# Edge stage of a two-layer graph network: output maps on transposed, unplaced sums, one wide placing product, weight products side by side

## The chip, the core and the metric

One core of a Trainium2 chip runs the whole program. The metric is the device time of one execution in microseconds; the engines are TensorE (PE, its weight loads PEld), VectorE (DVE), ScalarE (ACT), GpSimd (POOL) and SyncE (SP), each with its own instruction queue, tied by semaphores.

## What is computed

Two layers on 6250 nodes with 512 features and 100000 edges sorted by receiver. The first layer averages neighbour rows, and is not touched here. The second, whose edge part is the edge stage, is this (cut):

```python
tpw = h @ W_mlp4 / sqrt(64)                 # h: hidden values of an edge, made earlier
w1, w2, w3, w4 = split(tpw, 4, axis=-1)     # 128 each
s0, s1 = x0[sender], x1[sender]             # 128 and 128 x 3 features of the sender
y0, y1 = edge_attrs[:, 0:1], edge_attrs[:, 1:4]
p1 = w1 * s0 * y0
p2 = (w2 * s0)[:, :, None] * y1[:, None, :]
p3 = w3[:, :, None] * s1 * y0[:, None, :]
p4 = w4 * einsum('eum,em->eu', s1, y1) / sqrt(3)
msg0 = segment_sum(concatenate([p1, p4], -1), receiver)
msg1 = segment_sum(concatenate([p2, p3], 1), receiver)
out = concatenate([msg0 @ W_out0, msg1 @ W_out1], -1) / scale     # added to x
```

## The kernel before

The program runs its stages one after the other with a barrier between: layer norm and table, the first layer's edges, its nodes, the up maps, and from about 1540 us the edge stage, which ends with a short general pass for groups that don't fit the usual pattern (ten units in this data).

The edge stage goes over 196 steps of 512 edges (`d_step` on TensorE and VectorE, `step_d` on GpSimd, `inputs_d` on SyncE), four tiles of 128 edges in each; two steps make a pair, and a pair is added to one window of 128 output rows. GpSimd gathers the senders' rows four steps ahead, one indirect transfer per tile (L501). For a step:

- TensorE makes the edge weights of the next step (`edge_weights`, L1277): one product per tile, its 64 input rows in the lower or upper half of the array, 512 columns into PSUM bank 0, 1, 2 or 3. A tile's product waits until VectorE has read that bank for the step before.
- VectorE makes for each tile a selection of 32 columns, receiver equal to column times each of four edge attributes (L1055), and multiplies weights and sender rows (`products`, L1065 and L1068).
- TensorE sums by receiver (`sum_sides`, L1288 and L1298): each tile has a side of 32 output partitions, that is 32 columns of the array, so four tiles run beside one another. Banks 4 and 5 hold the sums of a pair.

For a pair, one step later: ScalarE copies banks 4 and 5 (`copy_sums`, L802 and L805). TensorE multiplies each of the eight 128-column blocks with a place matrix (`place_sums`, L1327), which transposes the block and moves its rows to their place in the window at once, into banks 6 and 7. ScalarE copies these (L810). TensorE applies the output maps (`output_maps`, L1345): eight products, the sums stationary, 128 columns of the map moving. ScalarE copies the result (L815 and L816), GpSimd adds it to the output in memory (`add_window`, L517), 9 steps behind its gathers (`ADD_LAG`). VectorE makes the place matrix (L1089).

The order on TensorE is written out by hand: in each step the weight products of tiles 0 and 1, then `place_sums` (first step of a pair) or `output_maps` (second step), then the weight products of tiles 2 and 3, then `sum_sides`.

Of the kernel before, what the change touches and what calls it, by code (L numbers as in the profile page):

```python
# [31 lines left out]
NW = NG // 2  # L32
B_SLOTS, B_LAG = 4, 5
D_SLOTS = 4
ADD_LAG = 9
SIDES = 4
SIDE = P // SIDES
DEAD = -1.0e6
# [5 lines left out]
def gnn_kernel(nc, x, src_g, dst_rows, dst_cols, attr_cols, feat_g, w_self, w_neigh, b_self, gamma, beta,  # L44
# [11 lines left out]
    with ExitStack() as ctx:  # L56
        def sb(name, shape, dt=F32):
            return ctx.enter_context(nc.sbuf_tensor(name, shape, dt))

        def sem(name):  # L60
            return ctx.enter_context(nc.semaphore(name))

        def carve(arena, sizes):

            views, at = [], 0
            for shape in sizes:
# [4 lines left out]
                if len(shape) == 3:  # L71
# [70 lines left out]
        h2T_t, up_t = carve(rows_in_work.rearrange("p a b -> p (a b)"), [(2, D), (2, D)])  # L142

        (prod, sel_any, h3_in, sum_sb, sumT_sb, o_sb, attr, w4_sb, wout_sb, rel_d, rel_x, dst_d, start_d, place, at_w,
         start_w) = carve(
            big, [(2 * TJ, 8 * MUL), (TJ, 4, P), (D_SLOTS, HALF), (8 * MUL,), (8 * MUL,), (2, D), (NG * TJ * 4,),
                  (D,), (4, MUL), (NG * TJ,), (NG * TJ,), (NG * TJ,), (NG * 2,), (2, P), (NW,), (NG,)])
# [13 lines left out]
        need_i = sb("need_i", [P, 1], I32)  # L161
        meta_t = sb("meta_t", [GP, 3, 2], I32)
        lane = sb("lane", [P, 1])


        psum = ctx.enter_context(nc.psum_tensor("psum", [P, 8, D], F32))
# [28 lines left out]
        def hold(eng):  # L195

            eng.sem_inc(s_held, 1)
# [96 lines left out]
        class EdgeSemsD:  # L294

            def __init__(self, name, slots):
                self.slots = slots
                self.bufs = min(2, slots)
                self.hidden_in = [sem(f"{name}_hidden_in{s}") for s in range(slots)]
                self.idx_in = [sem(f"{name}_idx_in{s}") for s in range(slots)]  # L300
                self.rows_in = [sem(f"{name}_rows_in{s}") for s in range(slots)]
                self.relw = sem(f"{name}_rel_window")
                self.weights = sem(f"{name}_edge_weights")
                self.prod = sem(f"{name}_products")
                self.sum_x = sem(f"{name}_first_sums")
                self.tile = [sem(f"{name}_side_summed{a}") for a in range(SIDES)]
                self.place = sem(f"{name}_place_made")
# [9 lines left out]
        dm = EdgeSemsD("d", D_SLOTS)  # L317
        dx = EdgeSemsD("dx", 1)
        s_dw = sem("d_weights_in")
        s_attr = sem("d_edge_attributes_in")  # L320
        s_dst_d = sem("d_dst_columns_in")
# [142 lines left out]
        def _(pool):  # L464
# [43 lines left out]
            def add_window(x_, target, stage, g, s, k, first=False):  # L508

                row = window_row(g)  # L510
                pool.wait_ge(x_.staged, k + 1 + x_.bufs)
                if first:
                    hold(pool)
                else:
                    pool.wait_ge(x_.added, k * 16)
                    pool.sem_inc(x_.stage_free, 1)  # L516
# [51 lines left out]
            pool.sem_inc(dm.stage_free, dm.bufs)  # L568

            def step_d(i, s):  # L570

# [41 lines left out]
        def _(act):  # L613
# [178 lines left out]
            for x_ in (dm, dx):  # L792
                act.sem_inc(x_.x_copied, 1)
                act.sem_inc(x_.y_copied, 1)
                act.sem_inc(x_.T_copied, 1)
                act.sem_inc(x_.staged, x_.bufs)

            def copy_sums(x_, w, per_pair):

# [12 lines left out]
            def copy_o(x_, w, s):  # L812
                act.wait_ge(x_.o, w + 2)
                act.wait_ge(x_.stage_free, w + 1)
                nc.scalar.activation(o_sb[:, s, 0:MUL], psum[:, 6, 0:MUL], ACT.Copy)  # L815
# [4 lines left out]
            def pair_d(w, s):  # L820
                copy_sums(dm, w, 2)
                copy_T(dm, w)
                copy_o(dm, w, s)

            with act.Fori(0, NW // 2) as i:
                for s in range(2):
                    pair_d(i * 2 + s, s)
            barrier(act, 4)

            def general_d(x_, g, w, k):  # L830
                copy_sums(x_, k, 1)
                copy_T(x_, k)
                copy_o(x_, k, 0)
            general_pass(act, dx, general_d)


        @block.vector
        def _(dve):
# [235 lines left out]
            def d_step(i, s, first=False):  # L1074

                k = i * D_SLOTS + s
                for j in range(TJ):
                    col = k * TJ + j
                    dve.wait_ge(dm.tile[j], k + 1)
                    select_y(sel_y[:, s % 2 * TJ + j, :, :], rel_d[:, bass.ds(col, 1)], attr[:, bass.ds(col * 4, 4)],  # L1080
                             SIDE)
                    if j == 0:
                        dve.wait_ge(dm.rows_in[s], (i + 1) * 16 * TJ)
                    products(dm, s, k, j)
                if s % 2 == 1:
                    w = i * 2 + s // 2
                    if not first:
                        dve.wait_ge(dm.T, w)
                    nc.vector.tensor_scalar(place[:, s // 2, :], iota_n[:, :], at_w[:, bass.ds(w, 1)], None,  # L1089
                                            ALU.is_equal).then_inc(dm.place, 1)  # L1090

            for s in range(D_SLOTS):
                d_step(0, s, first=True)
            with dve.Fori(1, NG // D_SLOTS) as i:
                for s in range(D_SLOTS):
                    d_step(i, s)
            barrier(dve, 4)

            def general_d(x_, g, w, k):
# [14 lines left out]
        def _(pe):  # L1114
# [148 lines left out]
            for x_ in (dm, dx):  # L1263
                for a in range(SIDES):
                    pe.sem_inc(x_.tile[a], x_.bufs)
                pe.sem_inc(x_.T, 1)
                pe.sem_inc(x_.o, 1)

            def edge_weights(x_, i, s, k, i2):

# [49 lines left out]
            def place_sums(x_, w, s2):  # L1320

                pe.wait_ge(x_.x_copied, w + 2)
                pe.wait_ge(x_.y_copied, w + 2)
                pe.wait_ge(x_.staged, w + x_.bufs)
                pe.wait_ge(x_.place, w + 1)
# [3 lines left out]
                last.then_inc(x_.T, 1)  # L1329

            def transpose_sum(x_, w):
                pe.wait_ge(x_.x_copied, w + 2)
# [17 lines left out]
            def d_step(i, s, known=None):  # L1350

                k = i * D_SLOTS + s
                i1, s1 = (i, s + 1) if s + 1 < D_SLOTS else (i + 1, 0)
                w = i * 2 + s // 2
                for i2 in range(2):
                    if known is None or known + 1 < NG:
                        edge_weights(dm, i1, s1, k + 1, i2)
                    if i2 == 0 and (known is None or known >= 2):
                        if s % 2 == 0:
                            place_sums(dm, w - 1, 1 - s // 2)  # L1360
                        else:
# [5 lines left out]
            for s in range(D_SLOTS):  # L1367
                d_step(0, s, known=s)
            with pe.Fori(1, NG // D_SLOTS - 1) as i:
# [4 lines left out]
            place_sums(dm, NW - 1, 1)  # L1374
            output_maps(dm, NW - 1)
            barrier(pe, 4)

            def general_d(x_, g, w, k):
# [67 lines left out]
```

## Time and profile before

| | us |
|---|---|
| median of 3 runs (3056.71 to 3065.71) | 3060.15 |
| profiled execution, its own time | 3061.97 |
| its span, first to last instruction | 3060.3 |
| TensorE busy | 2716.2 |
| VectorE busy | 1939.1 |
| GpSimd busy | 1830.1 |
| ScalarE busy | 1237.7 |

The profile is of one execution. A row of a timeline gives the start in the span, the time from the start of the first to the end of the last instruction in it, engine, line, operation, output and input, shapes and count; a bracket gives the idle time before it and what ended it. TensorE instructions are pipelined, so the time that one costs is read from the start of one to the start of the next, not from its length. A product of FP32 shows as two instructions (two passes), a transpose as one.

### The profile page before, as it was taken

To read this page: it belongs to the slowest core of one execution; us is meant where nothing else is said; L and a number is where in the kernel's file an instruction comes from. 1 tells how busy PE (TensorE), PEld (TensorE's weight loads), DVE (VectorE), ACT (ScalarE), POOL (GpSimd) and SP (SyncE) were. 2 spreads that over 40 slices of the span, in tenths; PEclk is the share of its full clock that TensorE was granted. 3 is DMA by queue.
4 is the path that set the end of the run, shared out by engine and by line. 5 is a ranking of instruction groups with operands and counts; after the bars stand their busy time and mean duration, and the time that the engine had idled before them with its cause. 6 is when DMAs were issued, how large, how long until landed. Compare 5 with 4: busy or idle time off the path is not lost.

```text
span 3060.3 us, 68206 instructions
## 1 busy us (share of the span) xinstructions
PE 2716.2 (89%) x18312; PEld 1440.4 (47%) x18313; DVE 1939.1 (63%) x4638; ACT 1237.7 (40%) x3291; POOL 1830.1 (60%) x1891
## 2 busy tenths in 40 slices
PE   6992989988898888888869999999999999997676
PEld 3441444444444444445735555555555555554444
DVE  4551001123345567778279999999999999996333
ACT  3440666666666666665512222222222222222111
POOL 1112777777777777774056666666666666663221
PEclk9996998999999999999979999999999999999798
DMA  7772888899999999998377777787777777774322
GB/s 227 249 250 62 232 239 243 243 254 261 264 258 274 274 280 281 275 293 247 139 215 207 205 206 206 203 208 205 206 205 206 206 205 205 205 206 111 72 62 58
DMA packets 336806, 646.39 MB, mean 211 GB/s; under 512 B 101268, under 2 KB 157285, under 8 KB 336648
## 3 DMA queue, kind: packets, MB, share of 16 engines
q0 software_dynamic: 163456, 491.98, 59.4%
q1 hardware_dynamic: 106680, 111.87, 12.2%
q10 hardware_dynamic: 66640, 42.18, 4.5%
q8 instruction: 14, 0.23, 0.0%
q14 instruction: 16, 0.13, 0.0%
HBM read 500.52 MB, written 145.31 MB: 211 GB/s over the span
## 4 chain that ended last, share of the span: by engine, by line
PE 60%; issue 11%; DMA 7%; DVE 7%; POOL 7%; ACT 5%; ACTq 1%; POOLq 1%; DVEq 0%; SPq 0%
PE psum L1277 15%; PE psum L1298 8%; PE psum L1345 7%; PE psum L1288 6%; PE psum L1327 6%; PE psum L1205 4%; PE psum L1191 3%; DMA rows_alone<-table,src_idx 3%; POOL rows_alone L501 3%; PE psum L1162 3%; POOL work L501 3%; PE psum L1179 2%; PE psum L1316 2%; PE psum L1310 1%; DMA work<-table,src_idx 1%
## 5 line engine op out<-in xcount | busy, mean ns | idle before, releaser
L501 POOL DMA_INDIRECT rows_alone<-table,src_idx x832 | 816.9, 982 | 575.8 <-issue 327.1
L501 POOL DMA_INDIRECT work<-table,src_idx x784 | 769.4, 981 | 312.6 <-issue 217.2
L1277 PE MATMUL psum<-big 64*128 64x512 f32 x1648 | 481.7, 661 | 73.5 <-DMA big<-hidden 36.9
L1068 DVE TENSOR_TENSOR big<-psum,rows_alone 128x768 f32<-128x768 f32 x432 | 408.7, 946 | 0.0
L1205 PE MATMUL psum<-net 128*128 128x256 f32 (+1 forms) x1176 | 369.7, 437 | 12.5 <-DMA net<-in_feat_g 11.5
L1068 DVE TENSOR_TENSOR big<-psum,work 128x768 f32<-128x768 f32 x392 | 370.9, 946 | 0.0
L982 DVE TENSOR_SCALAR deg<-late 128x1 f32<-128x1 f32 x49 | 7.3, 150 | 526.5 <-DMA late<-acc 526.5
L1298 PE MATMUL psum<-big 128*32 128x256 f32 x4704 | 289.9, 379 | 0.0
L1055 DVE SCALAR_TENSOR_TENSOR big<-iota_n,big 128x128 f32<-128x128 f32 x784 | 269.3, 344 | 10.5 <-DMA big<-in_attr_cols 10.5
L1205 PEld LDWEIGHTS psum<-net 128*128 128x128 f32 (+1 forms) x1176 | 200.9, 197 | 133.3 <-issue 117.0
L815 ACT ACTIVATE big<-psum 128x128 f32<-128x128 f32 x108 | 30.0, 278 | 576.3 <-POOLq L516 530.9
L1345 PEld LDWEIGHTS psum<-big 128*128 128x128 f32 x1728 | 202.4, 193 | 88.0 <-issue 73.2
L1065 DVE TENSOR_TENSOR big<-psum,rows_alone 128x256 f32<-128x256 f32 x432 | 181.1, 419 | 95.3 <-PE psum L1277 79.8
L1298 PEld LDWEIGHTS psum<-big 128*32 128x32 f32 x4704 | 153.0, 110 | 185.5 <-issue 118.2
L1345 PE MATMUL psum<-big 128*128 128x128 f32 x1728 | 223.1, 283 | 12.2 <-ACT big L810 12.2
L702 ACT ACTIVATE net<-psum 128x256 f32<-128x256 f32 x588 | 186.7, 372 | 113.6 <-PE psum L1205 110.7
L1277 PEld LDWEIGHTS psum<-big 64*128 64x128 f32 x1648 | 134.2, 191 | 191.3 <-issue 145.9
L1179 PE MATMUL psum<-sums_sb,pick 128*128 128x512 f32 x392 | 221.8, 650 | 0.0
L1327 PEld LDWEIGHTS psum<-big 128*128 128x128 f32 x1568 | 182.4, 191 | 74.9 <-issue 74.9
L666 ACT ACTIVATE apart<-iota_n,away_t 128x32 f32<-128x32 f32 x784 | 187.7, 310 | 68.6 <-issue 63.3
L1288 PE MATMUL psum<-big 128*32 128x512 f32 x1568 | 209.7, 607 | 0.0
L810 ACT ACTIVATE big<-psum 128x1024 f32<-128x1024 f32 x108 | 110.7, 1025 | 231.6 <-PE psum L1327 219.6
(162 smaller groups left out, 3709.4 us busy)
## 6 DMA issues: line engine op xcount, KB each, us to landing
out<-big POOLq DMA_DIRECT2D x109, 256.0 KB, 4.1
big<-hidden SPq DMA_DIRECT2D x206, 128.0 KB, 2.0
acc<-work POOLq DMA_DIRECT2D x100, 256.5 KB, 4.4
hidden<-net ACTq DMA_DIRECT2D x98, 256.0 KB
rows_alone<-table,src_idx POOLq DMA_INDIRECT x832, 3.6
acc<-late POOLq DMA_DIRECT2D x50, 256.5 KB, 3.3
late<-acc SPq DMA_DIRECT2D x49, 256.5 KB
work<-in_x SPq DMA_DIRECT2D x49, 256.0 KB, 3.2
```

Source lines behind the costliest of these rows:

```text
L501: nc.gpsimd.indirect_dma_start(rows[s][:, j * D:(j + 1) * D], None, table, bass.IndirectOffsetOnAxis(ap=src_idx[s][:, j:j + 1], axis=0)).t ...
L666: nc.scalar.activation(apart[:, a * SIDE:(a + 1) * SIDE], iota_n[:, 0:SIDE], ACT.Abs, bias=away_t[:, bass.ds(k * TJ + a, 1)])
L702: nc.scalar.activation(to, psum[:, 5 + n, 0:HALF], ACT.Silu, scale=scales[n]).then_inc(net_silu[n], 1)
L1055: nc.vector.scalar_tensor_tensor(to, iota_n[:, 0:n].unsqueeze(1).to_broadcast([P, 4, n]), rel_of, y.unsqueeze(2).to_broadcast([P, 4, n]), ...
L1068: nc.vector.tensor_tensor(u.rearrange("p (a m c) -> p a m c", a=2, m=4)[:, :, 1:4, :], w[:, 2 * MUL:].rearrange("p (a c) -> p a c", a=2).u ...
L1179: last = nc.tensor.matmul(psum[:, 3, :], pick[:, s, P:], sums_sb[:, s % 2, 0:D], start=not final, stop=final, skip_group_check=True)
L1205: nc.tensor.matmul(psum[:, 5 + n, 0:HALF], w, h, start=True, stop=True).then_inc(net_layer[n], 1)
L1277: nc.tensor.matmul(psum[:, 2 * i2 + a, :], h3_in[part, s, i2 * P:(i2 + 1) * P], w4_sb[part, :], start=True, stop=True).then_inc(x_.weights, 1)
L1288: done = nc.tensor.matmul(psum[side, 4, :], sel_y[:, b, 0, :], prod[:, b, 0:D], start=first, stop=final, skip_group_check=True)
L1298: done = nc.tensor.matmul(to, sel_y[:, b, 1 + m, :], u, start=first and m == 0, stop=final and m == 2, skip_group_check=True)
L1327: last = nc.tensor.matmul(psum[:, 6 + c // 4, (c % 4) * P:(c % 4 + 1) * P], sum_sb[:, c * P:(c + 1) * P], place[:, s2, :], start=True, sto ...
L1345: last = nc.tensor.matmul(psum[:, 6, m * MUL:(m + 1) * MUL], sumT_sb[:, at * P:(at + 1) * P], wout_sb[:, 2 * min(m, 1) + c, :], start=(c = ...
```

## The change

Sums are no longer placed while they are transposed. TensorE transposes the eight blocks with the identity (`sides_transposed`), applies the maps with the map as the stationary operand, so that the three vector components go through as one product of 384 columns (`side_maps`), transposes the four blocks of the result back (`side_outputs`), and places all 512 columns with one product (`place_outputs`). ScalarE gets two more copies of 512 columns per pair. The weight products of all four tiles stand together, ahead of the rest of a step. VectorE makes one match (128 elements) and one selection product (512 elements) per step in place of four selections. The adds run 11 steps behind the gathers; the first two rounds of each loop are written out. Cut to its core (`...` marks what is left out):

```diff
-ADD_LAG = 9
+ADD_LAG = 11
...
             def add_window(x_, target, stage, g, s, k, first=False):
-                pool.wait_ge(x_.staged, k + 1 + x_.bufs)
+                pool.wait_ge(x_.staged, k + 1)
...
+            def copy_T_main(w):
+                act.wait_ge(dm.T, w + 2)
+                nc.scalar.activation(sumT_sb, flat[:, 6 * D:8 * D], ACT.Copy).then_inc(dm.T_copied, 1)
+            def copy_oT(w):
+                act.wait_ge(d_oT, w + 1)
+                nc.scalar.activation(oT_sb, psum[:, 6, :], ACT.Copy).then_inc(d_oT_copied, 1)
+            def copy_side_o(w):
+                act.wait_ge(d_side, w + 1)
+                nc.scalar.activation(side_o, psum[:, 7, :], ACT.Copy).then_inc(d_side_copied, 1)
+            def copy_o_main(w, s, first=False):
+                act.wait_ge(dm.o, w + 1)
+                if not first:
+                    act.wait_ge(dm.added, (w - 1) * 16)
+                copy_o(dm, w, s)
             def pair_d(w, s, known=None):
                 copy_sums(dm, w, 2)
-                copy_T(dm, w)
-                copy_o(dm, w, s)
+                if known is None or known >= 2:
+                    copy_o_main(w - 2, s, first=known is not None and known < 4)
+                copy_T_main(w)
+                if known is None or known >= 1:
+                    copy_side_o(w - 1)
+                copy_oT(w)
...
+            def matches(k):
+                nc.vector.tensor_tensor(match[:, :, :], iota_n[:, 0:SIDE].unsqueeze(1).to_broadcast([P, TJ, SIDE]),
+                                        rel_d[:, bass.ds(k * TJ, TJ)].unsqueeze(2).to_broadcast([P, TJ, SIDE]),
+                                        ALU.is_equal).then_inc(d_match, 1)
+            def selections_y(k, s):
+                for a in range(SIDES):
+                    dve.wait_ge(dm.tile[a], k + 1)
+                dve.wait_ge(d_match, k + 1)
+                nc.vector.tensor_tensor(
+                    sel_y[:, s % 2 * TJ:s % 2 * TJ + TJ, :, :],
+                    match[:, :, :].unsqueeze(2).to_broadcast([P, TJ, 4, SIDE]),
+                    attr[:, bass.ds(k * TJ * 4, TJ * 4)].rearrange("p (j c) -> p j c", c=4).unsqueeze(3)
+                    .to_broadcast([P, TJ, 4, SIDE]), ALU.mult)
...
                 k = i * D_SLOTS + s
+                selections_y(k, s)
+                dve.wait_ge(dm.rows_in[s], (i + 1) * 16 * TJ)
                 for j in range(TJ):
-                    col = k * TJ + j
-                    dve.wait_ge(dm.tile[j], k + 1)
-                    select_y(sel_y[:, s % 2 * TJ + j, :, :], rel_d[:, bass.ds(col, 1)], attr[:, bass.ds(col * 4, 4)],
-                             SIDE)
...
                     products(dm, s, k, j)
+                    if j == 1 and not last:
+                        dve.wait_ge(dm.prod, k * TJ + 1 + TJ * dm.slots)
+                        matches(k + 1)
...
-                for c in range(8):
-                    last = nc.tensor.matmul(psum[:, 6 + c // 4, (c % 4) * P:(c % 4 + 1) * P],
-                                            sum_sb[:, c * P:(c + 1) * P], place[:, s2, :], start=True, stop=True)
+            def sides_transposed(w, first=False):
+                pe.wait_ge(dm.x_copied, w + 2)
+                pe.wait_ge(dm.y_copied, w + 2)
+                if not first:
+                    pe.wait_ge(dm.staged, w - 1)
+                    pe.wait_ge(d_side_copied, w - 1)
+                for c in range(8):
+                    last = nc.tensor.transpose(psum[:, 6 + c // 4, (c % 4) * P:(c % 4 + 1) * P],
+                                               sum_sb[:, c * P:(c + 1) * P], ident[:, :])
+                last.then_inc(dm.T, 1)
+            def side_maps(w):
+                pe.wait_ge(dm.T_copied, w + 2)
+                for m, c, at, n in ((0, 0, 0, 1), (0, 1, 7, 1), (1, 0, 4, 3), (1, 1, 1, 3)):
+                    last = nc.tensor.matmul(psum[:, 6, m * P:(m + n) * P], wout_sb[:, 2 * m + c, :],
+                                            sumT_sb[:, at * P:(at + n) * P], start=(c == 0), stop=(c == 1),
+                                            skip_group_check=True)
+                last.then_inc(d_oT, 1)
+            def side_outputs(w, alone=False):
+                pe.wait_ge(d_oT_copied, w + 1)
...
+                for m in range(4):
+                    last = nc.tensor.transpose(psum[:, 7, m * P:(m + 1) * P], oT_sb[:, m * P:(m + 1) * P], ident[:, :])
+                last.then_inc(d_side, 1)
+            def place_outputs(w, s2, alone=False):
+                pe.wait_ge(d_side_copied, w + 1)
+                pe.wait_ge(d_place, w + 1)
...
+                nc.tensor.matmul(psum[:, 6, :], place[:, s2, :], side_o, start=True, stop=True).then_inc(dm.o, 1)
...
                 for i2 in range(2):
                     if known is None or known + 1 < NG:
                         edge_weights(dm, i1, s1, k + 1, i2)
-                    if i2 == 0 and (known is None or known >= 2):
-                        if s % 2 == 0:
-                            place_sums(dm, w - 1, 1 - s // 2)
-                        else:
-                            output_maps(dm, w - 1)
+                w_known = None if known is None else known // 2
+                if s % 2 == 0:
+                    if w_known is None or w_known >= 1:
+                        sides_transposed(w - 1, first=w_known is not None and w_known < 3)
+                else:
+                    if w_known is None or w_known >= 2:
+                        side_outputs(w - 2)
+                    if w_known is None or w_known >= 1:
+                        side_maps(w - 1)
                 sum_sides(dm, s, k, w, first=(s % 2 == 0), final=(s % 2 == 1))
+                if s % 2 == 1 and (w_known is None or w_known >= 2):
+                    place_outputs(w - 2, s // 2)
```

## Rows read from the trace of the kernel before

**Rows 1.** The page's first part: busy time of the engines, share of the span.
```profile
PE 2716.2 (89%) x18312; PEld 1440.4 (47%) x18313; DVE 1939.1 (63%) x4638; ACT 1237.7 (40%) x3291; POOL 1830.1 (60%) x1891
```
**Rows 2.** Busy time by stretch; columns: stretch, length, engines, granted clock, DMA share, GB/s.
```profile
2000.00:2100.00 100.00, 100.00 (x885) 53.50 (x878) 95.63 (x196) 23.73 (x39) 68.30 (x71) 1.00 0.79 205
```
**Rows 3.** Order of time on TensorE, one pair of steps in the edge stage.
```profile
2200.72 2.05 PE L1327 MATMUL psum<-big 128*128 128x128 f32 x16
2202.70 1.13 PE L1277 MATMUL psum<-big 64*128 64x512 f32 x4
2203.76 1.06 PE L1288 MATMUL psum<-big 128*32 128x512 f32 x8
2204.64 1.48 PE L1298 MATMUL psum<-big 128*32 128x256 f32 x24
2206.05 1.13 PE L1277 MATMUL psum<-big 64*128 64x512 f32 x4
2207.11 2.05 PE L1345 MATMUL psum<-big 128*128 128x128 f32 x16
2209.09 1.13 PE L1277 MATMUL psum<-big 64*128 64x512 f32 x4
...
2213.50 0.38 PE L1327 MATMUL psum<-big 128*128 128x128 f32 x1
```
**Rows 4.** Order of time on VectorE: one tile, and the start of a step.
```profile
2202.02 0.34 DVE L1055 SCALAR_TENSOR_TENSOR big<-iota_n,big 128x128 f32<-128x128 f32 x1
2202.28 0.42 DVE L1065 TENSOR_TENSOR big<-psum,rows_alone 128x256 f32<-128x256 f32 x1
2202.62 0.94 DVE L1068 TENSOR_TENSOR big<-psum,rows_alone 128x768 f32<-128x768 f32 x1
2203.48 0.34 DVE L1055 SCALAR_TENSOR_TENSOR big<-iota_n,big 128x128 f32<-128x128 f32 x1
...
2213.60 0.42 DVE L1065 TENSOR_TENSOR big<-psum,work 128x256 f32<-128x256 f32 x1 [0.34 <-PE psum L1277]
```
**Rows 5.** Order of time on TensorE in the second step, which has no maps yet.
```profile
1569.15 1.99 PE L1277 MATMUL psum<-big 64*128 64x512 f32 x8
1571.06 1.07 PE L1288 MATMUL psum<-big 128*32 128x512 f32 x8
```
**Rows 6.** General pass: order of time on TensorE; L1336's lengths (ns, min/median/max).
```profile
2853.74 1.46 PE L1316 MATMUL psum<-big 128*128 128x256 f32 x6
...
2855.04 1.02 PE L1310 MATMUL psum<-big 128*128 128x512 f32 x2
...
2884.55 1.06 PE L1336 MATMUL psum<-ident,big 128*128 128x128 f32 x8 [0.82 <-issue]
...
L1336 PE MATMUL psum<-ident,big x80: 272/273/300, 2858.2 to 3046.8; 128*128 128x128 f32 x80
```
**Rows 7.** First layer's edges: a full-array segment between two of other shapes.
```profile
607.86 3.70 PE L1191 MATMUL psum<-work 128*128 128x512 f32 x8
611.50 1.75 PE L1205 MATMUL psum<-net 16*128 16x256 f32 x6
```
**Rows 8.** Start of the edge stage on VectorE: a tensor-tensor of two SBUF operands.
```profile
1542.12 0.97 DVE L1034 TENSOR_TENSOR big<-big,rel 128x784 f32<-128x784 f32 x1
```
**Rows 9.** General pass: four weight products together, and VectorE's first product behind them.
```profile
3014.15 1.99 PE L1277 MATMUL psum<-big 64*128 64x512 f32 x8
...
3015.31 0.42 DVE L1065 TENSOR_TENSOR big<-psum,rows_alone 128x256 f32<-128x256 f32 x1 [2.71 <-PE psum L1277]
```
**Rows 10.** End of the last step: last sums, ScalarE copies, last add.
```profile
2809.65 1.48 PE L1298 MATMUL psum<-big 128*32 128x256 f32 x24
...
2811.36 0.60 ACT L805 ACTIVATE big<-psum 128x512 f32<-128x512 f32 x1 [0.79 <-PE psum L1298]
...
2814.12 1.02 ACT L810 ACTIVATE big<-psum 128x1024 f32<-128x1024 f32 x1 [2.16 <-PE psum L1327]
...
2818.86 0.86 POOL L517 DMA_DIRECT2D out<-big  x1 [7.50 <-ACT big L816]
```

More of the change, by code:

```diff
@@ L163, in gnn_kernel @@
         lane = sb("lane", [P, 1])
+        match = sb("match", [P, TJ, SIDE])
         psum = ctx.enter_context(nc.psum_tensor("psum", [P, 8, D], F32))
@@ L795, in _ @@
                 act.sem_inc(x_.T_copied, 1)
-                act.sem_inc(x_.staged, x_.bufs)
+            act.sem_inc(dx.staged, 1)
             def copy_sums(x_, w, per_pair):
@@ L832, in general_d @@
                 copy_T(x_, k)
+                wait_o(x_, k)
                 copy_o(x_, k, 0)
@@ L1076, in d_step, with place_of @@
+            def place_of(w, s2, first=False):
+                if not first:
+                    dve.wait_ge(dm.o, w - 1)
+                nc.vector.tensor_scalar(place[:, s2, :], iota_n[:, :], at_w[:, bass.ds(w, 1)], None,
+                                        ALU.is_equal).then_inc(d_place, 1)
+            def d_step(i, s, first=False, last=False):
                 k = i * D_SLOTS + s
+                selections_y(k, s)
+                dve.wait_ge(dm.rows_in[s], (i + 1) * 16 * TJ)
                 for j in range(TJ):
-                    col = k * TJ + j
@@ L1092, in _ @@
-            for s in range(D_SLOTS):
-                d_step(0, s, first=True)
-            with dve.Fori(1, NG // D_SLOTS) as i:
+                    products(dm, s, k, j)
+                    if j == 1 and not last:
+                        dve.wait_ge(dm.prod, k * TJ + 1 + TJ * dm.slots)
+                        matches(k + 1)
+                if s % 2 == 1 and not (first and k == 1):
+                    place_of(i * 2 + s // 2 - 1, 1 - s // 2, first=first and k <= 5)
+            matches(0)
@@ L1095, in _ @@
+            for i in range(2):
+                for s in range(D_SLOTS):
+                    d_step(i, s, first=True)
+            with dve.Fori(2, NG // D_SLOTS - 1) as i:
                 for s in range(D_SLOTS):
                     d_step(i, s)
+            for s in range(D_SLOTS):
+                d_step(NG // D_SLOTS - 1, s, last=s == D_SLOTS - 1)
+            place_of(NW - 1, 1)
             barrier(dve, 4)
@@ L1318, in sum_any @@
                 done.then_inc(x_.tile[j], 1)
[L1320 to L1325, printed above, removed]
-                for c in range(8):
-                    last = nc.tensor.matmul(psum[:, 6 + c // 4, (c % 4) * P:(c % 4 + 1) * P],
-                                            sum_sb[:, c * P:(c + 1) * P], place[:, s2, :], start=True, stop=True)
-                last.then_inc(x_.T, 1)
+            def sides_transposed(w, first=False):
+                pe.wait_ge(dm.x_copied, w + 2)
+                pe.wait_ge(dm.y_copied, w + 2)
+                if not first:
+                    pe.wait_ge(dm.staged, w - 1)
+                    pe.wait_ge(d_side_copied, w - 1)
+                for c in range(8):
+                    last = nc.tensor.transpose(psum[:, 6 + c // 4, (c % 4) * P:(c % 4 + 1) * P],
+                                               sum_sb[:, c * P:(c + 1) * P], ident[:, :])
+                last.then_inc(dm.T, 1)
@@ new lines, in side_maps @@
+            def side_maps(w):
[7 more added lines that the diff above has]
+                pe.wait_ge(d_oT_copied, w + 1)
+                if alone:
+                    pe.wait_ge(d_side_copied, w)
+                else:
+                    pe.wait_ge(dm.T_copied, w + 3)
+                for m in range(4):
+                    last = nc.tensor.transpose(psum[:, 7, m * P:(m + 1) * P], oT_sb[:, m * P:(m + 1) * P], ident[:, :])
+                last.then_inc(d_side, 1)
@@ L1331, in transpose_sum @@
+            def place_outputs(w, s2, alone=False):
+                pe.wait_ge(d_side_copied, w + 1)
+                pe.wait_ge(d_place, w + 1)
+                if alone:
+                    pe.wait_ge(dm.staged, w)
+                else:
+                    pe.wait_ge(d_oT_copied, w + 2)
+                nc.tensor.matmul(psum[:, 6, :], place[:, s2, :], side_o, start=True, stop=True).then_inc(dm.o, 1)
             def transpose_sum(x_, w):
@@ L1373, in _ @@
                 d_step(NG // D_SLOTS - 1, s, known=NG - D_SLOTS + s)
-            place_sums(dm, NW - 1, 1)
-            output_maps(dm, NW - 1)
+            sides_transposed(NW - 1)
+            side_outputs(NW - 2)
+            side_maps(NW - 1)
+            place_outputs(NW - 2, 0)
+            side_outputs(NW - 1, alone=True)
+            place_outputs(NW - 1, 1, alone=True)
             barrier(pe, 4)
```

44 lines of the change are left out of this document (20 added, 24 removed).

## The prediction

> **What bounds the kernel now.** I read the share line of the page first, then the busy time by stretch, then the order of time of TensorE and of VectorE inside one stretch. The share line gives TensorE 89% of the span [rows 1]; that is a mean over stages, so it only says where to look. The stretch from 2000 to 2100 us lies in the edge stage, the only stage that the diff touches, and there TensorE is busy for all 100.00 of 100 us at the full 2.4 GHz (granted clock 1.00), VectorE for 95.63, ScalarE for 23.73, GpSimd for 68.30 [rows 2]. A busy TensorE could still be a waiting one, so I read the order of time: one pair of steps (512 edges each) takes 2213.50 - 2200.72 = 12.78 us, and every segment starts where the one before ends [rows 3]. VectorE waits for TensorE's weight products at the start of a step (0.34 us, released by L1277) [rows 4]. So TensorE's own work sets the pace, and 98 pairs x 12.78 = 1252 us of the span hang on it.
>
> **Price list from the old pair** (start to start) [rows 3]. W, two weight products side by side: 1.06 us (2202.70 to 2203.76). S, the sums by sides: 0.88 + 1.41 = 2.29. The placing products and the output maps, eight 128-column products of two passes each: 1.98 apiece. Check: 4 x 1.06 + 2 x 2.29 + 2 x 1.98 = 12.78.
> Three more prices come from other stretches. A full-array pass costs its columns: six passes of 256 columns take 1.30 us, 0.217 each, so 0.43 for 512 and 0.325 for 384 [rows 6]. Eight transposes, one pass each, run 1.06 us, the last of them shown 0.273 long, so (1.06 - 0.273) / 7 = 0.112 apiece [rows 6]; a 128-column pass in the maps costs the same, about 0.111. And a segment pays for changing the shape of the array: eight passes of 512 columns behind a 32-column segment and ahead of a 16-row one take 3.64 us against 8 x 0.43 = 3.44, so 0.20 per segment [rows 7]; the same 0.20 is in W (1.06 against 2 x 0.43) and in the placing products (1.98 against 16 x 0.111 = 1.78) [rows 3].
>
> **The change on TensorE, per pair.**
> The four W become two merged ones. The early step that has no maps shows such a pair of W: 1571.06 - 1569.15 = 1.91 us instead of 2.12 [rows 5]. So -0.42 per pair.
> The eight placing products (1.98) go; eight transposes of the unplaced sums come: 0.20 + 8 x 0.112 = 1.10 (0.90 if no shape change were paid). So -0.88.
> The output maps keep 1024 columns of two passes, now in four products with the map stationary: four passes of 128 and four of 384 columns, 0.45 + 1.30 = 1.75, where sixteen passes of 128 cost 1.78. Four transposes back stand ahead of them in the same shape: 0.45. Together 0.20 + 2.20 = 2.40 against 1.98, so +0.42.
> The wide placing product is new: two passes of 512 columns between S and W, 0.86 + 0.20 = 1.06 (0.86 to 1.06). So +1.06.
> Sum: -0.42 - 0.88 + 0.42 + 1.06 = +0.18, a pair of 12.96 us. In columns times passes it reads: placing and maps were 4096, and become 1024 + 512 + 2048 + 1024 = 4608; merging W and having seven shape changes instead of eight gives most of that back, not all.
> The Trainium skill has two rules here that disagree. Its page TensorEngine Tiling (Array Packing), Key Properties, says that a change of tiling mode drains TensorE, which is the 0.20 of the rows. Its page TensorE: Matmul & The Clock Gate, Part 2, says that the next weights are loaded during the running product if row groups do not conflict or the background buffer takes them; if that covered the new segments, each would cost its passes alone, which is the first rival below. The same page, Terms, calls the transpose mode four times faster for FP32; by that figure twelve transposes would cost 12 x 0.056 instead of 12 x 0.112, 0.67 us less per pair, and the time would come out near 3026. The transposes of [rows 6] run at half the price of a two-pass product, not a quarter, and I go by them.
>
> **VectorE, and the wait that the merging adds.** Before, a tile costs 1.46 us start to start (2202.02 to 2203.48): the selection 0.26, the products 0.34 + 0.86 [rows 4]. After, a step has one match (128 elements) and one selection product (512 elements). No row has them; a tensor-tensor of 784 elements takes 0.97 [rows 8], one of 256 takes 0.42 [rows 4], so 1.04 ns an element and about 0.29 and 0.69, less 0.08 of overlap as between the present ones: 0.21 and 0.61. A step falls from 4 x 1.46 = 5.82 to 4 x 1.20 + 0.82 = 5.62. With TensorE as the bound that is worth nothing by itself.
> The merging does touch VectorE. The weight products of tiles 2 and 3 write banks that the last two products of the step before read, so TensorE now stands in front of them until VectorE's last product is through; queued behind it are the transposes, the sums of the step, and the next weights for which VectorE waits. Before, the placing products or maps stood ahead of that wait as cover. The steps are now uneven: a step with transposes takes TensorE 1.91 + 1.10 + 2.29 = 5.30, one with the maps 1.91 + 2.40 + 2.29 + 1.06 = 7.66. In the short one TensorE reaches the third weight pass at 5.30 + 0.96 = 6.26 after the start of the previous W. VectorE starts its products 1.16 after that start (3014.15 to 3015.31) [rows 9]; three products of 1.20, a last one of 0.34 + 0.95 and the match make 1.16 + 3.60 + 1.29 + 0.21 = 6.26. A dead heat; with a semaphore's way and a weight load exposed I take 0.1 us per pair (0 to 0.3). In the long step VectorE has over a microsecond to spare, which hides the selection and the place.
> ScalarE copies more but lies beside S: the map's copy (0.60 for 512 columns [rows 10]) with ways of 0.1 is done 0.8 after the maps, S takes 2.29. The output copy starts after the placing product and has the merged W (1.91) until the transposes want its bank. GpSimd's adds lag by 11 steps instead of 9, while the outputs come about two steps later; a third of GpSimd's time is free [rows 2], and the gathers that it runs ahead of VectorE keep their order, so I cost that at nothing; without that cover each late step would show as VectorE waiting for rows.
>
> **The ends.** The pipeline is one pair deeper. Before, from the last S (2809.65 + 1.41 = 2811.06) to the issue of the last add (2818.86) lie 7.8 us [rows 10]. After, the last transposes, copy (1.02), back transposes, maps, copy, placing product of pair 96, its output copy, then the same for pair 97 follow each other: last output staged some 10.8 us after S. If the add of pair 97 also waits until that of pair 96 has landed, about 12.8. So +3 to +5 us; I take +5. Behind it lie ten overflow units, whose code only gets a wait under another name: nothing.
>
> **Sum.** The start has no placing yet, so about 97 pairs count: 97 x 0.18 = 17, 97 x 0.1 = 10, tail 5: +32 us. The profiled execution is 3061.97 (its span 3060.3), 1.8 above the median of the runs: 3061.97 + 32 - 1.8 = 3092.
>
> **Rivals.**
> 1. Faster: the new segments do not pay the change of shape (three times 0.20: transposes, maps, placing product). The long step falls to 7.26. The short one stays at 5.30, since VectorE's last product holds it there. Pair 12.56, -0.22 x 97 = -21, tail +5: 3061.97 - 16 - 1.8 = 3044. For it: S starts without an extra first interval in [rows 3]. Against: the full-array segment between narrow ones paid in [rows 7], as W, placing and maps do in [rows 3]. It decides from about 0.2 us saved per pair on. Chance 0.14, with the faster transpose in it.
> 2. Nothing gained or lost in the loop: half of those charges fall away, or the transposes ahead of S pay less; pair 12.78, tail +5: 3065. Chance 0.12 (3055 to 3075).
> 3. Slower still: the wait for VectorE's last product costs 0.3 rather than 0.1, because the match or a product takes longer there; every 0.1 is 10 us: 3111. For it: the dead heat above. Against: the long step gives slack that the short one can draw on. Chance 0.10.
> 4. The forecast, 3078 to 3104: chance 0.64.
>
> **Range and chances.** From 3055 to 3111 holds rivals 2 and 4 and half of 3, about 0.81; rival 1 is left out. The forecast's own range is 3078 to 3104. About 0.3% (9 us) can be told from no change: faster than 3051 is rival 1 and a little more, 0.15; slower than 3069 is rivals 3, 4 and the upper part of 2, 0.77; between, 0.08.
>
> **What would show it.** In the changed kernel's order of time: a merged W of about 1.9 us; eight transposes between W and S, 1.1 us start to start; four transposes and maps 2.4; the placing product 1.06 between S and W; a pair near 13.05 with steps of about 5.4 and 7.7; TensorE still busy all the time, its clock at 1.00, and VectorE's waits for L1277's successor longer, near 1.5 us per pair instead of 0.5. Wrong would be: segments at their bare passes (rival 1), a short step well above 5.4 with TensorE idle ahead of the third weight pass (rival 3), or any wait of TensorE for a ScalarE copy, which I put at nothing.

## The result and the profile after

The changed kernel takes 3096.93 us (median of 4 runs, 3094.05 to 3098.45) where the kernel before takes 3062.12 beside it: a ratio of 1.0114 (95% interval 1.0096 to 1.0132). The forecast was 3092, the range 3055 to 3111. The profiled execution has a span of 3092.4 us, 32.1 more than before.

First the page of the changed kernel: busy time of the engines, to be read beside [rows 1].

```profile
PE 2758.6 (89%) x17332; PEld 1380.3 (45%) x17333; DVE 1874.2 (61%) x4246; ACT 1353.3 (44%) x3487; POOL 1830.7 (59%) x1891
```

TensorE has a thousand instructions less and is busy 42 us longer, 26 of them in the edge stage (14 lie ahead of 1500 us, in stages that the change does not touch, where the granted clock was 0.91 on the mean instead of 0.93). VectorE has 65 us less to do, and the time is longer all the same. The busy times of the same stretch as in [rows 2] (columns: stretch, length, PE, PEld, DVE, ACT, POOL, granted clock, DMA share, GB/s) show why the second does not help:

```profile
2000.00:2100.00 100.00, 100.00 (x799) 46.58 (x798) 88.28 (x162) 33.59 (x55) 68.99 (x71) 1.00 0.78 204
```

TensorE is still busy all the time at 2.4 GHz; VectorE has only become idler (88.28 of 100 instead of 95.63). Then the order of time on TensorE over one pair of steps, the counterpart of [rows 3] (start, length, engine, line, operation, shapes, count):

```profile
2200.73 1.09 PE L1381 MATMUL psum<-ident,big 128*128 128x128 f32 x8
2201.76 1.06 PE L1341 MATMUL psum<-big 128*32 128x512 f32 x8
2202.64 1.48 PE L1351 MATMUL psum<-big 128*32 128x256 f32 x24
2204.05 2.18 PE L1330 MATMUL psum<-big 64*128 64x512 f32 x8
2206.16 0.66 PE L1402 MATMUL psum<-ident,big 128*128 128x128 f32 x4
2206.65 1.90 PE L1389 MATMUL psum<-big 128*128 128x128 f32 x8
2208.48 1.06 PE L1341 MATMUL psum<-big 128*32 128x512 f32 x8
2209.37 1.48 PE L1351 MATMUL psum<-big 128*32 128x256 f32 x24
2210.78 1.13 PE L1413 MATMUL psum<-big 128*128 128x512 f32 x2
2211.83 1.99 PE L1330 MATMUL psum<-big 64*128 64x512 f32 x8
2213.75 0.44 PE L1381 MATMUL psum<-ident,big 128*128 128x128 f32 x2
```

From transposes to transposes it is 2213.75 - 2200.73 = 13.02 us instead of 12.78, and again every segment starts where the one before ends. Start to start: transposes (L1381) 1.03, sums 2.29, weight products (L1330) 2.11, transposes back and maps (L1402, L1389) 2.32, sums 2.30, placing product (L1413) 1.05, weight products 1.92.

**Where the 32 us lie.** The first weight products that wait for VectorE, before and after:

```profile
1559.56 6.38 PE L1277 MATMUL psum<-big 64*128 64x512 f32 x8 [7.32 <-DVE big L1068]
```
```profile
1560.26 5.77 PE L1330 MATMUL psum<-big 64*128 64x512 f32 x8 [8.55 <-DVE big L1097]
```

From there to the end of the last sums, before took 2811.06 - 1559.56 = 1251.5 us and after takes 2833.57 - 1560.26 = 1273.3: +21.8. From there to the last add, 7.8 us before [rows 10] and 2850.53 - 2833.57 = 17.0 after: +9.2. The remaining 1.1 lie ahead of and behind the stage: the first of these marks is 0.7 later, and from the last add to the end of the span it takes 241.4 us before and 241.9 after. The end of the stage behind the last sums, TensorE and the adds:

```profile
2833.57 1.13 PE L1413 MATMUL psum<-big 128*128 128x512 f32 x2
2835.91 1.07 PE L1381 MATMUL psum<-ident,big 128*128 128x128 f32 x8 [1.21 <-ACT big L817]
2838.18 0.83 PE L1402 MATMUL psum<-ident,big 128*128 128x128 f32 x4 [1.21 <-ACT big L823]
2838.80 3.42 PE L1389 MATMUL psum<-big 128*128 128x128 f32 x8
...
2845.71 0.86 POOL L518 DMA_DIRECT2D out<-big  x1 [8.46 <-ACT big L817]
2850.53 0.86 POOL L518 DMA_DIRECT2D out<-big  x1 [3.95 <-DMA out<-big]
```

TensorE waits for a ScalarE copy at each turn (the brackets; the two placing products that follow wait 0.78 and 0.92 us), the last add waits for the one before it to land (4.82 us), and the last maps (L1389) take 3.42 us where 1.90 is their length in the stage: behind two waits of 1.21 us the granted clock was 0.55 on the mean of the maps (2838.80 to 2842.22), near the lower of its two levels, 1.2 of 2.4 GHz.

### The profile page after: what moved, and what is told of

Same layout as the page of the kernel before. It is cut to its first block, busy times and chain, and to the rows that moved or that the text cites. A ratio compares the mean times of both kernels' runs of the same rounds, so it can differ in the third digit from the quotient of the medians.

```text
span 3092.4 us, 65640 instructions
## 1 busy us (share of the span) xinstructions
PE 2758.6 (89%) x17332; PEld 1380.3 (45%) x17333; DVE 1874.2 (61%) x4246; ACT 1353.3 (44%) x3487; POOL 1830.7 (59%) x1891
## 4 chain that ended last, share of the span: by engine, by line
PE 69%; issue 8%; POOL 6%; DMA 6%; DVE 5%; ACT 3%; ACTq 1%; POOLq 1%; SPq 0%; DVEq 0%
PE psum L1330 14%; PE psum L1351 8%; PE psum L1341 6%; PE psum L1389 6%; PE psum L1184 5%; PE psum L1258 5%; PE psum L1244 4%; PE psum L1413 3%; PE psum L1381 3%; PE psum L1215 3%; POOL rows_alone L504 3%; PE psum L1232 3%; DMA rows_alone<-table,src_idx 2%; POOL work L504 2%; PE psum L1402 2%
## 5 line engine op out<-in xcount | busy, mean ns | idle before, releaser
L1330 PE MATMUL psum<-big 64*128 64x512 f32 x1648 | 448.7, 642 | 75.8 <-DMA big<-hidden 38.1
L1330 PEld LDWEIGHTS psum<-big 64*128 64x128 f32 x1648 | 169.4, 191 | 295.2 <-issue 235.9
L831 ACT ACTIVATE big<-psum 128x512 f32<-128x512 f32 x98 | 58.6, 598 | 379.7 <-PE psum L1402 379.7
L1094 DVE TENSOR_TENSOR big<-psum,work 128x256 f32<-128x256 f32 x392 | 162.7, 415 | 48.2 <-PE psum L1330 48.1
L1244 PE MATMUL psum<-work 128*128 128x512 f32 x392 | 189.6, 628 | 1.2 <-ACT work L731 1.2
L680 ACT ACTIVATE sums_sb<-psum 128x512 f32<-128x512 f32 x196 | 117.2, 598 | 162.5 <-PE psum L1223 162.5
L1389 PE MATMUL psum<-big 128*128 128x384 f32 (+1 forms) x784 | 188.1, 383 | 0.0
L823 ACT ACTIVATE big<-psum 128x1024 f32<-128x1024 f32 x98 | 100.5, 1025 | 197.6 <-PE psum L1381 197.6
```

Of the source, the lines that this page charges most:

```text
L1094: nc.vector.tensor_tensor(u.rearrange("p (a c) -> p a c", a=2)[:, :, 0:MUL], w[:, 0:2 * MUL].rearrange("p (a c) -> p a c", a=2), row[:, 0: ...
L1244: last = nc.tensor.matmul(psum[:, 4, :], hT_b[:, 0, c * P:(c + 1) * P], ws_sb[:, c, :], start=(c == 0), stop=(c == KC - 1))
L1330: nc.tensor.matmul(psum[:, 2 * i2 + a, :], h3_in[part, s, i2 * P:(i2 + 1) * P], w4_sb[part, :], start=True, stop=True).then_inc(x_.weights, 1)
L1389: last = nc.tensor.matmul(psum[:, 6, m * P:(m + n) * P], wout_sb[:, 2 * m + c, :], sumT_sb[:, at * P:(at + n) * P], start=(c == 0), stop=( ...
```

## The experiments

My theory: TensorE's own segments set the pair; each costs its columns and about 0.2 us for the change of the array's shape; on top the merged weight products wait 0.2 us for VectorE's last product, behind the short step (the one with the transposes). Rivals: the merging itself is the loss; VectorE's relief is worth something; a segment costs its passes alone; a wide moving operand is a gain that the transposes back hide. Times are medians, and ratios are to the kernel before on the same chip, 3066.55 beside e1 to e4 and 3064.85 beside e5 to e8. The changed kernel's 3096.93 was taken with 3062.12 beside it, so a difference from it is good to a few us; the pairs in the traces are firmer.

**e1, the merging alone,** on the kernel before:

```diff
                 for i2 in range(2):
                     if known is None or known + 1 < NG:
                         edge_weights(dm, i1, s1, k + 1, i2)
-                    if i2 == 0 and (known is None or known >= 2):
-                        if s % 2 == 0:
-                            place_sums(dm, w - 1, 1 - s // 2)
-                        else:
-                            output_maps(dm, w - 1)
+                if known is None or known >= 2:
+                    if s % 2 == 0:
+                        place_sums(dm, w - 1, 1 - s // 2)
+                    else:
+                        output_maps(dm, w - 1)
```

> The kernel before with one part of the change alone: the four weight products of a step stand together, ahead of the placing products or the maps; sums, placing, maps and selections as before. My theory (TensorE's own work sets the pair, and a change of the array's shape costs about 0.2 us): two W of 1.06 become one of 1.91 in each step, the pair goes from 12.78 to 12.36, 97 pairs give -41 us, about 3021; TensorE doesn't wait for VectorE's last product, since it gets there 6.18 + 0.96 = 7.14 us after the start of the last W and VectorE is through at about 6.8. Rival (the merging is where the changed kernel loses, since TensorE now stands in front of VectorE's last product): no gain, 3062 to 3080, with W in both steps well above 1.91.

Measured: 3027.72 us, ratio 0.9881 (0.9851 to 0.9911), faster than both kernels. Its order of time on TensorE:

```profile
2202.62 1.99 PE L1277 MATMUL psum<-big 64*128 64x512 f32 x8
2204.53 2.05 PE L1345 MATMUL psum<-big 128*128 128x128 f32 x16
...
2208.81 1.99 PE L1277 MATMUL psum<-big 64*128 64x512 f32 x8
2210.72 2.05 PE L1327 MATMUL psum<-big 128*128 128x128 f32 x16
...
2215.00 0.69 PE L1277 MATMUL psum<-big 64*128 64x512 f32 x1
```

Both merged weight products take 1.91 (2204.53 - 2202.62, 2210.72 - 2208.81), the pair 12.38. So the merging is a gain of some 39 us, and the rest of the change loses more than that, some 69.

**e2, the merging and the merged selections.** In place of `select_y` ahead of each tile's products:

```diff
+                selections_y(k, s)
+                dve.wait_ge(dm.rows_in[s], (i + 1) * 16 * TJ)
                 for j in range(TJ):
...
-                    dve.wait_ge(dm.tile[j], k + 1)
-                    select_y(sel_y[:, s % 2 * TJ + j, :, :], ...)
...
                     products(dm, s, k, j)
+                    if j == 1 and not last:
+                        dve.wait_ge(dm.prod, k * TJ + 1 + TJ * dm.slots)
+                        matches(k + 1)
```

> As e1_weights_together, and the match and the merged selection of the changed kernel in place of the four selections. My theory: VectorE's relief lies beside TensorE and is worth nothing: the same as e1_weights_together within 6 us, about 3021, pair 12.36, with VectorE waiting longer. Rival (VectorE's work counts): 10 to 40 us under e1_weights_together.

Measured: 3025.72 us, 0.9871 (0.9843 to 0.9898); the intervals of e1 and e2 overlap nearly whole. The same stretch in e1 and in e2 (columns as above):

```profile
2000.00:2100.00 100.00, 100.00 (x904) 58.74 (x903) 97.30 (x202) 24.88 (x40) 70.97 (x73) 1.00 0.80 212
```
```profile
2000.00:2100.00 100.00, 100.00 (x905) 56.64 (x904) 94.04 (x171) 24.98 (x40) 72.74 (x74) 1.00 0.80 212
```

VectorE's 97.30 become 94.04, and TensorE is the bound in both.

**e6, the merged selections alone,** the edit of e2 without that of e1:

> The kernel before with the match and the merged selection of the changed kernel, and nothing else. My theory: TensorE sets the pair, VectorE's relief is worth nothing: as before within 6 us, pair 12.78. Rival (VectorE's work counts when it is not held up by other changes): 10 us or more under the kernel before.

Measured: 3062.05 us, 0.9997 (0.9988 to 1.0007): no change. VectorE's part of the change is worth nothing by itself.

**e3, the changed kernel with the weight products apart again.**

```diff
+                w_known = None if known is None else known // 2
                 for i2 in range(2):
                     if known is None or known + 1 < NG:
                         edge_weights(dm, i1, s1, k + 1, i2)
-                w_known = None if known is None else known // 2
-                if s % 2 == 0:
+                    if i2 == 1:
+                        continue
+                    if s % 2 == 0:
...
```

> The changed kernel with the weight products apart again: tiles 0 and 1, then the transposes or the maps, then tiles 2 and 3, then the sums. My theory: W costs 4 x 1.06 = 4.24 a pair where the changed kernel has 1.92 + 2.11 = 4.03, so +0.21 x 97 = +20 us, about 3117; the wait for VectorE's last product is gone, the shape changes are back. Rival (the merging is the loss): back towards the kernel before, 3060 to 3085.

Measured: 3125.25 us, 1.0201 (1.0172 to 1.0230): 28 us above the changed kernel, not 20. The order of time around the transposes, in pairs that follow one another, shows the difference:

```profile
2208.24 1.13 PE L1330 MATMUL psum<-big 64*128 64x512 f32 x4
2209.53 1.06 PE L1381 MATMUL psum<-ident,big 128*128 128x128 f32 x8 [0.16 <-issue]
...
2221.66 1.13 PE L1330 MATMUL psum<-big 64*128 64x512 f32 x4
2222.76 1.09 PE L1381 MATMUL psum<-ident,big 128*128 128x128 f32 x8
...
2236.22 1.06 PE L1381 MATMUL psum<-ident,big 128*128 128x128 f32 x8 [0.16 <-issue]
```

```profile
2208.60 0.68 ACT L817 ACTIVATE big<-psum 128x384 f32<-128x384 f32 x1
...
2222.03 0.68 ACT L817 ACTIVATE big<-psum 128x384 f32<-128x384 f32 x1
```

The transposes write the bank that ScalarE's output copy (second fence) still reads until 2208.60 + 0.68 = 2209.28 and, in the next pair, 2222.71; with only half the weight products between the placing product and the transposes, that copy is no longer covered. These weight products last 1.29 in the first pair and 1.10 in the second, instead of 1.06. So the pairs are 13.23 us, as forecast, and 13.46 in turn (the idle time of 0.16 stands ahead of 42 of the 86 transposes between 1650 and 2790 us). Why the transposes start 0.25 behind the end of the copy in one pair and 0.05 in the next is not shown. In the changed kernel the merged 1.92 us cover the copy.

**e4, the changed kernel with the match behind the last product.**

```diff
-                    if j == 1 and not last:
+                    if j == TJ - 1 and not last:
                         dve.wait_ge(dm.prod, k * TJ + 1 + TJ * dm.slots)
                         matches(k + 1)
```

> The changed kernel with the match of the next step made after the last product of a step instead of after the second. My theory: VectorE's last product ends 0.2 us earlier, the W of the short step falls from 2.11 to about 1.91, pair 12.82, -19 us, about 3077. Rival (the 0.2 in that W is no wait but a charge that comes with what stands ahead of it): no change, 3097.

Measured: 3074.67 us, 1.0033 (1.0019 to 1.0048), some 22 us under the changed kernel. Both merged weight products now take 1.92:

```profile
2201.90 1.99 PE L1330 MATMUL psum<-big 64*128 64x512 f32 x8
2203.82 0.66 PE L1402 MATMUL psum<-ident,big 128*128 128x128 f32 x4
...
2209.49 1.99 PE L1330 MATMUL psum<-big 64*128 64x512 f32 x8
2211.41 1.09 PE L1381 MATMUL psum<-ident,big 128*128 128x128 f32 x8
...
2214.72 0.70 PE L1330 MATMUL psum<-big 64*128 64x512 f32 x2
```

The pair is 12.82. So the 0.2 was the wait for VectorE's last product. The busy share had not shown it: TensorE is busy for 100.00 of 100 us in both kernels. How it came about is in the weight loads of the changed kernel. These are the weight products behind the short step, their loads and a pass:

```profile
2217.06 0.30 PEld L1330 LDWEIGHTS psum<-big 64*128 64x128 f32 x4 [0.41 <-DVE big L1097]
2217.60 0.19 PEld L1330 LDWEIGHTS psum<-big 64*128 64x128 f32 x1 [0.24 <-issue]
2218.03 0.39 PEld L1330 LDWEIGHTS psum<-big 64*128 64x128 f32 x3 [0.24 <-issue]
2218.12 0.29 PEld L1330 LDWEIGHTS psum<-big 64*128 64x128 f32 x2
2218.12 1.12 PE L1330 MATMUL psum<-big 64*128 64x512 f32 x3
```

The last two rows are of a narrower window, in which only what still runs is counted; they start with tile 3. Behind the long step (its weight products start at 2211.83):

```profile
2212.37 0.19 PEld L1330 LDWEIGHTS psum<-big 64*128 64x128 f32 x2 [0.23 <-issue]
```

VectorE in the same short step, its match and the last product (tile 3's):

```profile
2215.39 0.28 DVE L1105 TENSOR_TENSOR match<-iota_n,big 128x128 f32<-128x128 f32 x1
...
2217.12 0.95 DVE L1097 TENSOR_TENSOR big<-psum,rows_alone 128x768 f32<-128x768 f32 x1
```

And in e4 the last product, tile 3's load and the passes that follow:

```profile
2201.76 0.94 DVE L1097 TENSOR_TENSOR big<-psum,rows_alone 128x768 f32<-128x768 f32 x1
2202.75 0.30 PEld L1330 LDWEIGHTS psum<-big 64*128 64x128 f32 x3
2202.86 0.60 PE L1330 MATMUL psum<-big 64*128 64x512 f32 x2
```

Behind the long step the weights of both tiles 2 and 3 are loaded 0.54 us in, one pass ahead of their use. Behind the short step only tile 2's are (2217.60). VectorE's last product ends at 2217.12 + 0.95 = 2218.07, just after tile 2's pass could start (2218.03); tile 3's weights are loaded 0.05 later, and its pass starts with that load (2218.12) instead of behind it, so the load is no longer hidden. In e4 the product ends at 2202.70, the load starts 0.05 later and the passes 0.11 behind the load, and the weight products take their 1.92: a full pass of lead is not needed, the time of the semaphore and of a load (0.05 + 0.11) is enough. The changed kernel misses that by 0.20: 0.04 + 0.05 + 0.11.

**e5, the changed kernel with one more segment of one pass,** between the two parts of the sums in the long step; its result goes nowhere:

```diff
+                if extra:
+                    pe.wait_ge(d_side_copied, w - 1)
+                    nc.tensor.transpose(psum[:, 7, 0:P], ident[:, :], ident[:, :])
                 for m in range(3):
                     for a, b, side in tiles:
```

> The changed kernel with one more transpose per pair, of the identity, between the two parts of the sums in the long step; its result goes nowhere. My theory (a segment pays for the change of shape going in and coming out): 0.11 for its pass and 0.2 for the two changes, +0.31 x 97 = +30 us, about 3127. Rival (a segment costs only its passes, the next weights load during the running product): +0.11 x 97 = +11 us, about 3108.

Measured: 3132.55 us, 1.0219 (1.0202 to 1.0236), some 36 us above the changed kernel; 0.40 more per pair would be 39.

```profile
2205.59 1.06 PE L1341 MATMUL psum<-big 128*32 128x512 f32 x8
2206.59 0.33 PE L1349 MATMUL psum<-ident 128*128 128x128 f32 x1
...
2208.28 1.13 PE L1416 MATMUL psum<-big 128*128 128x512 f32 x2
```

Sums with the transpose between them take 2208.28 - 2205.59 = 2.69 instead of 2.29: 0.40 for a pass of 0.11, so 0.29 for two changes of shape, against 0.20 expected. Passes alone are refuted. What part of the 0.29 is the array running empty and what part a weight load that nothing hides, the run does not separate. The Trainium skill's page TensorEngine Tiling (Array Packing), Key Properties, states that changing the tiling mode drains TensorE. This run's 0.29 fits that; the size is from the rows.

**e7, the changed kernel with the transposed sums stationary in the maps,** as before the change: no transposes back, one copy less, adds 9 steps behind again.

```diff
             def side_maps(w):
                 pe.wait_ge(dm.T_copied, w + 2)
-                for m, c, at, n in ((0, 0, 0, 1), (0, 1, 7, 1), (1, 0, 4, 3), (1, 1, 1, 3)):
-                    last = nc.tensor.matmul(psum[:, 6, m * P:(m + n) * P], wout_sb[:, 2 * m + c, :],
-                                            sumT_sb[:, at * P:(at + n) * P], ...)
-                last.then_inc(d_oT, 1)
+                for m in range(4):
+                    for c in range(2):
+                        at = ((0, 7), (4, 1), (5, 2), (6, 3))[m][c]
+                        last = nc.tensor.matmul(psum[:, 6, m * MUL:(m + 1) * MUL], sumT_sb[:, at * P:(at + 1) * P],
+                                                wout_sb[:, 2 * min(m, 1) + c, :], start=(c == 0), stop=(c == 1))
+                last.then_inc(d_side, 1)
```

> The changed kernel with the transposed sums as stationary operand of the maps, as before the change: the result comes out untransposed, so the four transposes back and one copy go, and the pipeline is one pair shorter; eight transposes, the wide placing product, merged weights and merged selections stay. My theory: transposes back and maps of 2.32 us become maps of 1.98, pair 12.68, -33 us and some 4 off the end, about 3060. Rival (the map as stationary operand, with its wide moving operand, is a gain that the transposes back only hide): no better than the changed kernel, 3090 or more.

Measured: 3056.48 us, 0.9982 (0.9971 to 0.9993), 40 us under the changed kernel. The maps take 1.98 again (2203.53 to 2205.51) where transposes back and maps took 2.32, and the pair is 12.68 (2201.41 to 2214.09, from weight products to weight products). Of the 40 us, 33 are 97 times that difference, and 7 lie in the end of the stage: the last add is issued 10.0 us behind the last sums (2801.36 to 2811.36), not 17.0.

```profile
2201.41 2.18 PE L1321 MATMUL psum<-big 64*128 64x512 f32 x8
2203.53 2.05 PE L1382 MATMUL psum<-big 128*128 128x128 f32 x16
2205.51 1.06 PE L1332 MATMUL psum<-big 128*32 128x512 f32 x8
...
2214.09 2.18 PE L1321 MATMUL psum<-big 64*128 64x512 f32 x8
```

**e8, e7 with the match behind the last product:**

> e7_after_sums_stationary, and the match behind the last product as in e4_after_match_last. My theory: the two savings add up, since one is TensorE's own work in the long step and the other a wait in the short step: pair 12.48, about 3040, still above e1_weights_together, since eight transposes and a wide placing product (1.02 + 1.05) cost more than eight placing products (1.98). Rival (the wait moves to the long step once that is shorter): no better than e7_after_sums_stationary.

Measured: 3039.91 us, 0.9920 (0.9903 to 0.9937): the two savings add up, and the wait does not move. The pair is 12.48 (placing product to placing product):

```profile
2202.78 1.12 PE L1391 MATMUL psum<-big 128*128 128x512 f32 x2
...
2215.26 1.13 PE L1391 MATMUL psum<-big 128*128 128x512 f32 x2
```

Some 12 us are left to e1, and 14 to e2, whose loop differs from that of e8 in the placing (transposing and placing in one go, a copy less) and in where the match stands.

## Why the prediction was right

- The bound: TensorE's own work. It holds after the change (100.00 of 100 us) but for the wait of 0.20 in 13.02 that e4 takes out, and e6 and e2 show that VectorE's relief is worth nothing while it does.
- The merged weight products: 1.91 was forecast and 1.92 stands behind the long step; e1 shows 39 us for them alone, against 41.
- Eight transposes: 1.10 forecast, 1.03 measured; transposes back and maps 2.40 against 2.32; the wide placing product 1.06 against 1.05. A transpose cost half of a two-pass product, as [rows 6] had it, not a quarter. The terms of the new segments were 0.16 too high in all, since by the same prices of a pass the transposes paid 0.13 for their change of shape (1.03 - 0.90), and the transposes back and maps 0.12 (2.32 - 2.20), where 0.20 was taken for each.
- The wait for VectorE's last product: the place and the dead heat were right, and the size was off: 0.20 per pair instead of 0.1. VectorE's times came out as worked out (match 0.20 start to start for 0.21, selection 0.60 for 0.61; its last product is through 6.24 behind the start of the weight products for 6.26). TensorE came sooner, since the transposes are shorter: 5.23 for the short step instead of 5.30, so 6.20 at the third pass instead of 6.26. So VectorE is 0.04 late, the way to the load takes 0.05 and the load 0.11; the 0.1 that was put down for all of it was too little.
- These two errors, 0.16 too high and 0.1 too low, partly cancel in the loop: forecast 12.96 + 0.1 = 13.06, measured 13.02, or +21.8 us instead of +27 (97 pairs at +0.24 would be 23; the first steps differ).
- The end: +9.2 instead of +5. Two things were not in the term. The placing product of pair 95 and its output copy stand between the last sums and the last transposes, which start 2.34 us behind the sums (2833.57 to 2835.91), where the first product behind the sums started 1.0 behind them before (2811.06 to 2812.06). And the last maps take 1.5 us longer at the lower granted clock. That was read from the trace alone. In e7 the last transposes start 2.34 behind the sums too (2801.36 to 2803.70), its last maps take 2.09 and its last add comes 10.0 behind the sums; but its pipeline is a pair shorter as well, so no run tests either alone.
- That the spans differ by 32.1 us where +32 was forecast is luck: the loop came out 5 us shorter and the end 4 us longer than their terms, and 1.1 lie outside the stage.
- A sign that was half right: VectorE waits 0.99 us per pair for the weight products, not near 1.5, and another 0.47 for the sums.
- ScalarE hidden: right in the changed kernel, and e3 shows by how little. Without the merged weight products behind the placing product its output copy costs 0.23 in every other pair and 0.04 in the rest.
- Rival 1 (no charge for changes of shape) is refuted by e5 and by the 1.05 of the placing product; rival 3 named the right wait, at 0.2 rather than 0.3, but gave VectorE's times as the reason, which were as worked out; rival 2 asked for a pair of 12.78.

The change thus holds a gain (the merging, some 39 us), an indifferent part (the selections by themselves), and a loss that is larger than the gain. Between the pair of e1 (12.38) and that of the changed kernel (13.02) lie 0.64 us, and the runs share them out: 0.10 for placing in two goes instead of one (e8), 0.34 for the transposes back, with maps that cost the same columns (e7), and 0.20 for the wait that the place of the match brings (e4). The adds that run 11 steps behind and the rounds written out were not run alone; in the loop no segment of TensorE is left over for them.

## What to carry to other kernels

Where one engine's segments follow each other without a gap, add up its passes and its changes of shape per round, old and new, before anything else; an operand that is swapped to make wider products saves no columns, and every extra transpose has to be paid. Split a change into its parts and run each alone: here one part was the gain that the others hid. When products are moved together, look at whose result they now stand in front of, and let that result come early enough for the weight load too: here 0.16 us ahead of the pass (0.05 + 0.11).

## What the runs showed that was not expected

A single full-array pass between two 32-column segments cost 0.40 us for 0.11 of work (e5), so its two changes of shape cost 0.29, more than the 0.20 of a longer segment, as the weight products (1.06 against 0.86) pay it. And a tile whose product waits costs more than the wait: VectorE's result came 0.04 us after the pass could have started (2218.07 against 2218.03), and the segment lasted 0.19 us longer, since the way to the load and the load itself came on top.
